# A hybrid attention and expert kernel: another order at the entry of the attention bands and at the end of the program, and other places for two kinds of transfers

**Profiler page.** The page is one execution under the profiler, slowest core; times in us unless marked ns, Lnnn a source line. Parts: engine busy times, 40 slices in busy tenths (PEclk is TensorE's granted clock), DMA queues, the critical chain, the costliest instruction groups (busy, mean ns, idle before and its releaser), DMA issues. The chain is left out here.

```text
span 241.9 us, 9048 instructions; the slowest of 8 cores (237.9 to 241.9 us)
## 1 busy us (share of the span) xinstructions
PE 212.8 (88%) x3181; PEld 164.1 (68%) x3181; DVE 187.6 (78%) x1003; ACT 163.8 (68%) x496; POOL 148.5 (61%) x213
## 2 busy tenths in 40 slices
PE   0169999979799999999999979799999979999965
PEld 0167976747568786868777858586788858865434
DVE  0467979778468989898989868588998975889951
ACT  2027577568687989788979994599898673327351
POOL 5324559725985989798979986273644444017561
PEclk9999999999999999999999999999999999999995
DMA  6999396362243223340000000000000000000001
GB/s 74 290 329 288 54 237 179 105 166 86 80 130 89 84 83 85 89 136 5 4 7 3 4 4 3 0 3 1 3 1 1 0 3 0 0 4 0 22 22 45
DMA packets 18962, 16.44 MB, mean 68 GB/s; under 512 B 2965, under 2 KB 17254, under 8 KB 18918
## 3 DMA queue, kind: packets, MB, share of 16 engines
q1 hardware_dynamic: 18784, 15.86, 24.5%
q10 hardware_dynamic: 134, 0.02, 0.0%
HBM read 11.66 MB, written 4.20 MB: 66 GB/s over the span
## 5 line engine op out<-in xcount | busy, mean ns | idle before, releaser
L1102 ACT ACTIVATE E<-S,smin 128x140 f32<-128x140 f32 x128 | 51.1, 404 | 4.1 <-DVE smin L1031 4.1
L974 POOL TENSOR_TENSOR FR<-E,erec 128x280 f32<-128x280 f32 x64 | 41.3, 656 | 17.6 <-DVE erec L1040 16.5
L172 POOL TENSOR_TENSOR rs<-ve,halfneg 128x4 f32<-128x4 f32 x32 | 32.9, 1027 | 26.6 <-DVE ve L164 25.9
L1169 PE MATMUL VP<-keep,FR 128*112 128x128 f32 (+2 forms) x256 | 37.7, 277 | 1.5 <-POOL FR L974 1.2
L1014 ACT ACTIVATE PT<-VP 112x512 f32<-112x512 f32 x48 | 28.4, 593 | 13.7 <-PE VP L1169 13.4
L1169 PEld LDWEIGHTS VP<-keep,FR 128*112 128x112 f32 (+2 forms) x256 | 27.6, 127 | 12.9 <-issue 7.5
L1102 ACT ACTIVATION_READ_ACCUMULATOR E<-S,smin 128x1 f32 x128 | 24.8, 194 | 0.0
L1031 DVE CUSTOM_DVE_ANT_0 S<-TR,tab 128x140 f32<-128x140 f32 x96 | 22.7, 298 | 0.0
L1152 PE MATMUL TR<-KEY,Q 32*32 32x140 f32 x768 | 19.6, 290 | 1.8 <-issue 1.8
L1184 PE MATMUL TB<-PT,V 112*32 112x64 f32 x1024 | 17.9, 221 | 1.0 <-issue 1.0
L1152 PE MATMUL PREP<-KEY,Q 32*32 32x140 f32 x256 | 18.0, 289 | 0.2 <-DVE yn L760 0.2
(11 more groups left out here) (349 smaller groups left out, 590.2 us busy)
## 6 DMA issues: line engine op xcount, KB each, us to landing
V<-values SPq DMA_DIRECT2D x72, 56.0 KB
att<-in_x SPq DMA_DIRECT2D x4, 512.0 KB, 9.0
xT<-in_xt SPq DMA_DIRECT2D x4, 512.0 KB, 15.3
values<-vtok SPq DMA_DIRECT2D x9, 224.0 KB, 2.7
tab<-bias_table SPq DMA_DIRECT2D x8, 210.0 KB
bias_table<-far SPq DMA_DIRECT2D x3, 210.0 KB
EW<-in_expw SPq DMA_DIRECT2D x1, 512.0 KB
out<-oT SPq DMA_DIRECT2D x4, 128.0 KB, 1.9
```

The lines of the kernel that those rows point to most:

```text
L172: inc(nc.gpsimd.tensor_tensor(rs[k][:, m, :], ve[k][:, m % 2, :], halfneg[:], ALU.pow), f"rs{k}")
L974: nc.gpsimd.tensor_tensor(frames[:, g % DEEP], E[:, g % DEEP], erec[:, g % DEEP, :].unsqueeze(2).broadcast_to([P, 2, NK]), ALU.mult).then_ ...
L1102: nc.scalar.activation(E[:, g % DEEP, t, :], S[:, g % DEEP, t, :], ACT.Exp, bias=smin[:, g % DEEP, t:t + 1], scale=-1.0, accum_out=esum[:, ...
L1169: ins = nc.tensor.transpose(PP[g % 2][0:keys_in, at:at + P], FR[:, g % DEEP, begin:begin + keys_in], ident)
```

**Old kernel.**

| | before |
|---|---|
| time, median of 3 runs | 245.49 us (244.42 to 256.34) |
| the profiled execution's own time | 243.91 us |
| its span, slowest core (core 2) | 241.9 us |
| spans of the cores | 237.9 to 241.9 us |
| TensorE busy | 212.8 us (88%) |
| VectorE busy | 187.6 us (78%) |
| ScalarE busy | 163.8 us (68%) |
| GpSimd busy | 148.5 us (61%) |
| DMA queue 1 (SyncE), share of 16 engines | 24.5% |

**Reference program.**

```python
x = x + _L0_conv_ref(_gn(x), ...)        # group norm, 32 groups
#   y = _ln(x); 7 x 7 neighbourhood attention, 4 heads of 32, with a bias table (rpb); projection
#   y = _ln(y) @ w1.T + bl1;  x = y + r
#   y = relu(_ln(x) @ w2.T + bl2);  y = _ln(y) @ w3.T + bl3;  x = y + r
t = _to_tokens(x)                        # 2 x 4096 tokens x 128
t = t + _L1_attn_ref(_ln_t(t), W, b)     # causal linear attention, features elu + 1
#   num / den from running sums of k v and of k over the tokens
t = t + _L1_ffn_ref(_ln_t(t), router_w, router_b, expert_w, expert_b)
#   router_probs = softmax(x @ router_w + router_b); top 2 of 8 experts
#   out = top_p[0] * expert[top_i[0]] + top_p[1] * expert[top_i[1]]
```

**Change tried.** It has six parts. VectorE reads its two band numbers into registers at the start of its program and not at the end of the front. GpSimd's scaling of band 5 moves from the end of the front behind pair 3, and that of band 6 from pair 4 to pair 5. The reciprocal of pair 3 is taken right after the score of pair 4 and not after that of pair 7. The three stores of late values go out one by one, ahead of window loads 16, 20 and 24, and not together ahead of load 24. The expert weights (512 KB) are sent in eight pieces between window loads 30 to 65, and not in one behind them. At the end TensorE makes experts 7 and output 1 ahead of the second transposition of the gates, and ScalarE scales units 5 and 6 and copies output 1 ahead of the copy of those gates.

```diff
--- before.py
+++ after.py
@@ -114,7 +114,8 @@
         late_set, late_in = sem("late_set"), sem("late_in")
         r_shifted, x_shifted = sem("r_shifted"), sem("x_shifted")
         EBX_ZERO, RANK_SET = 1, 1 + NE
-        LATE_IN = 16 * (5 + T)
+        EWPARTS = 8
+        LATE_IN = 16 * (4 + EWPARTS + T)
         small_in = sem("small_in")
         SMALL_IN = 16 * 4
 
@@ -589,7 +590,6 @@
                         rest(REST_AT[m])
                     if m in GAPS_AT:
                         clear_gaps(pool, GAPS_AT[m])
-                scaled(pool, 5)
                 pool.wait_ge(wide_ready, 2)
 
             def front_scalar(act):
@@ -672,6 +672,10 @@
             def front_vector(dve):
                 nonlocal band_of_dve, share_of_dve
 
+                dve.wait_ge(small_in, SMALL_IN)
+                band_of_dve = dve.value_load(own_band[0:1, 0:1], min_val=0, max_val=NBLK - OWN)
+                share_of_dve = dve.value_load(own_band[0:1, 1:2], min_val=0, max_val=SHARES - 1)
+
                 def moments(part):
                     dve.wait_ge(x_in[part], 16)
                     for c in range(part * NBLK // XPARTS, (part + 1) * NBLK // XPARTS):
@@ -780,8 +784,6 @@
                 dve.wait_ge(rest_done, 2)
                 nc.vector.tensor_copy(bias3[64:65, :, :], bres[0:1, 1]).then_inc(split_done, 1)
                 dve.wait_ge(split_done, 4)
-                band_of_dve = dve.value_load(own_band[0:1, 0:1], min_val=0, max_val=NBLK - OWN)
-                share_of_dve = dve.value_load(own_band[0:1, 1:2], min_val=0, max_val=SHARES - 1)
                 dve.wait_ge(table_steps, TABLE_IN)
 
             def front_tensor(pe):
@@ -911,8 +913,9 @@
             def late_values(i):
                 return vlate[:, slices(i)[0] - slices(LATE_GROUPS[0])[0]:, :][:, 0:len(slices(i)), :]
 
-            OUT_AT = 24
-            SCALED_LATE = {4: 6, 6: 7}
+            OUT_AT = {16 + 4 * n: i for n, i in enumerate(LATE_GROUPS)}
+            EW_AT = {30 + 5 * n: n for n in range(EWPARTS)}
+            SCALED_LATE = {3: 5, 5: 6, 7: 7}
             frames_zero = sem("frames_zero")
             s_made, scored, exp_done, rec_done, normed, p_turned, pv_done = (
                 sem(n) for n in ("s_made", "scored", "exp_done", "rec_done", "normed", "p_turned", "pv_done"))
@@ -925,13 +928,14 @@
                 for n, (ch, s) in enumerate(value_loads):
                     if n < EARLY_V:
                         continue
-                    if n == OUT_AT:
-                        for i in groups_of(NBLK - 1):
-                            values_out(sp, i, late_values(i))
+                    if n in OUT_AT:
+                        values_out(sp, OUT_AT[n], late_values(OUT_AT[n]))
                     load_values(sp, ch, s)
+                    if n in EW_AT:
+                        part = slice(EW_AT[n] * NE * P // EWPARTS, (EW_AT[n] + 1) * NE * P // EWPARTS)
+                        sp.dma_start(EW[:, part], expw[:, part]).then_inc(late_in, 16)
 
                 sp.dma_start(LW[:], laT).then_inc(late_in, 16)
-                sp.dma_start(EW[:], expw).then_inc(late_in, 16)
                 sp.dma_start(RW[:], rw).then_inc(late_in, 16)
                 sp.dma_start(v_bias[:], rows[:, ROWS.index("lbv"), :].broadcast_to([P, P])).then_inc(late_in, 16)
                 sp.dma_start(RB[:], rb.broadcast_to([P, NE])).then_inc(late_in, 16)
@@ -1049,10 +1053,13 @@
                 store_q(dve, QP, 1)
                 for g in range(PAIRS):
                     m, s = pair(g)
-                    recip(g + LEAD["recip"])
+                    if g != 1:
+                        recip(g + LEAD["recip"])
                     if g % HEADS == 0:
                         for h in range(HEADS):
                             score(g + HEADS + h)
+                            if g == 0 and h == 0:
+                                recip(3)
                             if g == 0 and h == 1:
                                 add_k(dve, QP, NBLK - 1)
                     if m == 0 and s - 1 in LATE_V:
@@ -1561,10 +1568,10 @@
                 gate_exp(1)
                 output(0)
                 products(4)
+                products(5)
+                products(6)
+                output(1)
                 gates(1)
-                products(5)
-                output(1)
-                products(6)
                 products(7)
                 output(2)
                 output(3)
@@ -2009,9 +2016,9 @@
                 experts(5, (1,))
                 output_bias(1)
                 experts(6)
+                experts(7)
+                output(1)
                 turn_gates(1)
-                output(1)
-                experts(7)
                 output_bias(2)
                 output(2)
                 output_bias(3)
```

**Outcome.** New time over old: 0.9946, so faster.

| | before | changed |
|---|---|---|
| time, median | 244.5 us (16 runs, 242.31 to 256.48) | 242.09 us (16 runs, 241.2 to 243.22) |
| ratio to before, 95% interval | | 0.9946 [0.9924, 0.9968] |
| the profiled execution's own time | 243.91 us | 242.18 us |
| its span, slowest core | 241.9 us (core 2) | 240.4 us (core 4) |
| median span of the eight cores | 239.4 us | 238.9 us |

The kernel is faster by 0.54%, or 0.0054 x 244.5 = 1.3 us. The ratio leaves disturbed runs such as the 256 us out, and therefore says less than the two medians do. In a later series the same kernel came out at 0.9876 [0.9801, 0.995], so the size of the gain is known only roughly. I had forecast 3.3 us.

A forecast was written before the change was run, and what follows sets the result against it. The prediction took the entry, waiting for the first scores, and the chain across engines at the end as bounds, not transfers. 1.4 + 0.4 + 1.5 = 3.3 us off a 244.8 us base gave 241.5 us, between 239.3 and 244.3 us.

The forecast's parts named there:

- 1.8 us at the entry: Where all engines wait for the first scores: 1.4 us from moving VectorE's two register reads, 0.4 us from pair 3's reciprocal.
- The step that failed: VectorE's two register reads, moved from the entry to the program start, fall into its image wait and save 1.4 us.
- Scaling band 5 later: At the entry, GpSimd's scaling of band 5 moves later and costs GpSimd nothing on the path; no gain counted.
- The earlier reciprocal of pair 3: At the entry, moved ahead of three scores it feeds GpSimd about 2 us sooner; counted as only 0.4 us.
- The transfers: They bound neither entry nor end: the queue fills only 24.5%, last window loads issued at about 101 us.
- The end, 1.5 us: Last stage: new order fills 1.96 us idle on ScalarE and GpSimd; last output starts about 236.5, not 238.05 us.
- The way to the other side: Attention bands absorb the earlier start, unit 7's later products cost the end its gain, weight pieces delay window loads: 246 us.

**Why the prediction was right on the end and wrong on the entry.**

I forecast 3.3 us less, of which 1.8 us at the entry and 1.5 us at the end, and 241.5 us. The kernel before took 244.5 us and the changed one 242.09 us, with a ratio of 0.9946 [0.9924, 0.9968], so 1.3 us less. A second series of the same kernel gave 0.9876 [0.9801, 0.995], about 3 us, and the two medians above lie 2.4 us apart. So the forecast total may be less far off than the 1.3 us say, but the entry gave nothing in either profile.

**The main cause of the measured gain is the new order at the end.** With that order alone the last stage, from its first scaled product to the last copy of the output, took 20.52 us for 21.98 us in the trace, and the time was 0.9908 [0.9855, 0.9962] of the kernel before. In the changed kernel the stage took 20.62 us. The parts of the change other than the reads and the end, alone, gave 0.9954 [0.9918, 0.9991], while their profile shows no gain (median span 239.7 us for 239.4 us); what they are worth stays open.

**The step that failed** was "At the start of the program VectorE waits for the image anyway, so I take off 1.4 us." It does wait, but for something else than the reads do. The reads wait for a semaphore that counts four small transfers, the band numbers issued last of them. All are issued by 2.4 us, beside 2 MB of image on another queue, and VectorE could begin to read only at 7.4 to 11.5 us; that the image is what holds them up is likely, but no run takes it away. In the kernel before, the first image part was there at 5.3 to 7.8 us. The reads then take 1.5 to 2.4 us more, so that VectorE started the moments at 11.2 us for 6.25 us and ended them at 16.05 us for 13.41 us (medians of the cores). It had worked in the pauses between the four parts before; now it did all eight moments in a row, 4.84 us, with parts of the image already waiting for it. Everything in the front hangs on the moments, and the last band was normalized 2.22 us later. The 1.85 us saved between the last band and the first score only paid this back: the first score came at 47.85 us for 47.48 us. With the reads alone moved the kernel took 243.96 us, 1.0014 [0.9971, 1.0057] of before, and its first score came 0.76 us later.

Two runs show the other side. With everything of the change kept, but the reads put behind the moments, into a wait for TensorE, the kernel took 239.72 us. With the reads in first place, but the two numbers sent ahead of the other small transfers with a semaphore of their own, VectorE began to read at 1.9 to 3.0 us, the moments ended at 13.49 us, and the time was 240.69 us, beside 241.62 us for the changed kernel on the same chip. Going out first is what mattered more: in the changed kernel the 8 bytes themselves landed at 5.8 to 10.0 us, and the rest of the four at most 1.1 us behind them. With the reads behind the moments the first score came at 45.95 us, 1.5 us ahead of the kernel before, a lead to which the shorter copy below also adds. The reads do hold VectorE for 1.65 us at the entry, so 1.4 us was a fair size for a place where they wait for nothing; the place was not such a one.

The other terms:

- "Scaling band 5 later costs GpSimd nothing on the path": true of GpSimd (on core 4 of the changed kernel the scaling ends at 57.55 us, ahead of the reciprocal of pair 4 at 57.90 us), but I had not seen that it frees VectorE. While GpSimd scaled band 5, VectorE's copy of one row of 384 bf16 numbers took 1.15 us; with the scaling moved it took 0.25 us. With the reads and the end left as they were, the first score followed the last normalized band by 2.36 us for 3.26 us. The row was in the profile of before, and 0.9 us of it is a wait. In the changed kernel this gain and that of the reads overlap, since the first score then waits for TensorE: 1.43 us, and not the 0.7 us that the two together would leave (3.26 - 1.65 - 0.9).
- The earlier reciprocal of pair 3, 0.4 us: pair 4 was indeed multiplied 0.6 us sooner after its score (3.22 us for 3.86 us). But pair 8 came 1.29 us later than before, and by pair 16 the trace shows none of the gain left. The scaling of band 7 now stands directly ahead of pair 8, behind pair 7 and not behind pair 6; the diff has this move, which my list of the parts left out. No run tests it alone. I would now put 0 here.
- The transfers: they bound neither place, as forecast. The queue's share went from 24.5% to 24.7%, and no wait for a window load stands among the longest waits from 48 to 80 us. No run has them alone.
- The end, 1.5 us: measured 1.36 us in the changed kernel and 1.46 us with the new order alone. The mechanism was as told. ScalarE and GpSimd no longer idle 1.96 us ahead of unit 5, output 2 is done before the last sum, and the last output starts as soon as that sum ends. But I had added the 1.5 us up on core 2, where TensorE's granted clock had fallen to half by output 2 and the last output began 0.76 us behind the last sum. On the other cores of the kernel before it began 0.05 to 0.76 us behind it, 0.05 us on four of them. What the new order gives on every core is an earlier last sum, by 0.98 us (from 20.15 to 20.19 us after the first product to 19.17 to 19.19 us). The last output itself took 0.71 us or up to 1.22 us in either order, as the clock fell before or after it; in that part the agreement with 1.5 us is luck.
- The way to the other side, that the bands absorb an earlier entry, came true in part: of leads over the changed kernel of 1.9 and 2.4 us at the first score in those two runs, about 1.5 us each were left at pair 16.

The Trainium skill bears on the short copy: "SBUF — State Buffer", section "SBUF: two separate sides", says that GpSimd and a VectorE instruction in a two-port mode, or with two inputs in SBUF, share a pair of ports, which the one that starts first holds for its whole instruction. The trace agrees as far as the waiting goes: the copy ended 0.1 us after GpSimd's scaling in the kernel with the reads alone moved (47.99 us and 47.88 us). In which mode the copy ran, the trace does not show. On the late small transfers, the Trainium skill, "DMA: Bandwidth & Descriptors", section "Queues, rings and completion order", says that a DMA engine takes turns between queues packet by packet. No run here shows the turns themselves. What the traces show is that 8 bytes sent first could be read at 1.9 to 3.0 us, while the whole set of four, sent beside the image, could be used at 7.4 to 11.5 us.

**What to carry to other kernels.**

An instruction moved into an engine's idle time brings its own wait along. Compare when its operand lands with when the idle time ends, and look for the semaphore it really waits for: one that counts several transfers is as late as the last of them. The size of a transfer says little: 8 bytes issued at 2.1 us behind three small transfers and beside a large one took until 5.8 to 10.0 us, and issued first at 0.7 us until 1.6 to 2.7 us. If a tiny operand is needed early, send it first, and with a semaphore of its own; or read it in a wait that begins after everything has landed.

At the end of a program, look for a short step that holds up an engine's long work for an operand from another engine, and let the work that is ready go first; idle times on two engines of the same length (1.96 us here) mark such a place. Read what it is worth from more than one core: here one core promised 1.5 us and every core gave 0.98 us, the rest hanging on the clock at the very end.

**What the runs showed of the hardware.**

- A tiny VectorE copy (1 x 384, bf16 to bf16, from one SBUF row to another) took 0.25 us alone and 1.14 to 1.16 us beside a GpSimd multiplication of 128 x 512 floats, the same on all cores of each kernel. The cast of as many floats right behind it took 0.35 us in both.
- The two register reads of VectorE held it for 1.65 us together at the entry (from 3.25 us to 1.6 us between the last normalized band and the first score), with 0.54 to 0.55 us for the first load instruction and 0.32 us for the second. At the start of the program they took 0.55 to 0.73 us and 0.32 to 1.20 us. The Trainium skill gives some 0.6 us as the floor of such a load ("DMA: Bandwidth & Descriptors", section "Latency and other measured facts"). The first read comes near it, at 0.54 us and more; the second, with 0.32 us, lies below it, and here the measurement decides.
- TensorE paused 0.6 to 2.05 us at one place in a run of matmuls that has no semaphore in it, with medians of the cores from 0.75 to 1.4 us by kernel. What it waits for is open.
- TensorE's granted clock fell to half, 1.2 GHz, between 231 and 240 us on every core of every kernel, on core 2 of the kernel before at 235.6 us, in its idle time of 1.94 us ahead of output 2; the four matmuls of the last output took 0.71 us at the full clock and 1.22 us at half. In a second profile of the changed kernel it was 0.71 us on all eight cores, with the reads alone moved 1.22 us on seven. The four matmuls of output 2 took more than 0.71 us on 12 of the 24 profiled cores that had the old order of the end, and 0.71 us on all 40 that had the new one.
- Eight bytes issued fourth on ScalarE's queue at 2.1 us, beside the image on SyncE's, landed at 5.8 to 10.0 us on the eight cores of the changed kernel; issued first at 0.7 us they landed at 1.6 to 2.7 us.
